# A fused transformer block: the second cross attention's queries from three half precision products

### What does this kernel compute?

```python
q = jnp.einsum('...i,hio->...ho', query, Wq)      # query: layer norm of x, 8 x 100 x 128
k = jnp.einsum('...i,hio->...ho', key, Wk)        # key: the context, 8 x 1444 x 128
...
logits = jnp.einsum('...ihj,...khj->...hik', q, k) * scale
...
probs = jax.nn.softmax(logits, axis=-1)
```

### Which lines change?

`merged_qk` is kept as a high and a low half precision part, written by ScalarE (high) and VectorE (the difference, four new subtractions of 128 x 512). The layer norm's transpose, ahead of the attention, is kept as a high and a low half precision part too: ScalarE writes the high part where it wrote `xT`, and VectorE subtracts it (one new subtraction of 128 x 800). Each head's query product becomes three half precision products that accumulate in PSUM, in place of one float32 product.

```diff
--- before.py
+++ after.py
@@ -1072,7 +1072,7 @@
 def merged_weights(core, name):
 
 
-    return {"ffn": (core.merged_qk, ("Wq", "Wk")), "expert0": (core.merged_vo, ("Wv",))}[name]
+    return {"ffn": (core.qk_high, ("Wq", "Wk")), "expert0": (core.merged_vo, ("Wv",))}[name]
 
 
 def feed_forward_phase(core, name, bias, gain, shift, gate):
@@ -1160,7 +1160,8 @@
                                                ACT.Copy)
                 ins.then_inc(sem(f"{name}_merged_ready"), 1)
             act.wait_ge(sem("xT_psum"), XT[name])
-            nc.scalar.activation(halves(core.xT[:, :], HALF), ps[:, 6:8, 0:HALF], ACT.Copy
+            dst = core.xT if name == "ffn" else core.x1_high
+            nc.scalar.activation(halves(dst[:, :], HALF), ps[:, 6:8, 0:HALF], ACT.Copy
                                  ).then_inc(sem("xT_ready"), 1)
 
         @block.vector
@@ -1175,6 +1176,20 @@
             add_gated(core, link, gate, core.xn)
             layer_norm(core, link, core.xn, core.x)
             dve.sem_inc(sem("added"), 1)
+            if name == "ffn":
+                for q in range(2):
+                    dve.wait_ge(sem("ffn_merged_ready"), q + 1)
+                    split = [t[:, 8 * q:8 * q + 8, :].rearrange("d (a r) o -> d r a o", r=2)
+                             for t in (core.qk_low, core.qk_high)]
+                    for r in range(2):
+                        nc.vector.tensor_tensor(split[0][:, r, :, :],
+                                                ps[:, 2 * q + r, :].rearrange("d (a o) -> d a o", a=4),
+                                                split[1][:, r, :, :], ALU.subtract)
+            else:
+                dve.wait_ge(sem("xT_ready"), XT[name])
+                nc.vector.tensor_tensor(halves(core.x1_low[:, :], HALF), ps[:, 6:8, 0:HALF],
+                                        halves(core.x1_high[:, :], HALF), ALU.subtract)
 
 
 def side_order_1(first, last):
@@ -1328,9 +1343,12 @@
                     pe.wait_ge(free, turn + 1)
                     if kind == "q":
                         for h in range(HC * a, HC * a + HC):
-                            ins = nc.tensor.matmul(bank[:, (h % HC) * S:(h % HC + 1) * S],
-                                                   core.merged_qk[:, UNIT * unit + h, :],
-                                                   core.xT[:, bass.ds(n * S, S)], start=True, stop=True)
+                            for k, (left, right) in enumerate(((core.qk_high, core.x1_high),
+                                                               (core.qk_low, core.x1_high),
+                                                               (core.qk_high, core.x1_low))):
+                                ins = nc.tensor.matmul(bank[:, (h % HC) * S:(h % HC + 1) * S],
+                                                       left[:, UNIT * unit + h, :], right[:, bass.ds(n * S, S)],
+                                                       start=(k == 0), stop=(k == 2), skip_group_check=True)
                     elif kind == "tr":
                         if a == 0:
                             pe.wait_ge(sem(f"x0_context_loaded{u}"), layer1_loaded(n, u))
@@ -1907,8 +1925,11 @@
         core = Core(nc, stack, dram, out)
         core.expert_parts = nc.dram_tensor("expert_parts", (NE, D, 4, FF), F16, kind="Internal").ap()
         core.router_rows = nc.dram_tensor("router_rows", (NE, NTOK), F32, kind="Internal").ap()
-        core.merged_qk = core.sb("merged_qk", [D, H, D])
+        core.qk_high = core.sb("merged_qk_high", [D, H, D], F16)
+        core.qk_low = core.sb("merged_qk_low", [D, H, D], F16)
         core.merged_vo = core.sb("merged_vo", [D, H, D])
+        core.x1_high = core.sb("x1_input_high", [D, NTOK], F16)
+        core.x1_low = core.sb("x1_input_low", [D, NTOK], F16)
         core.mask_raw = core.sb("x1_mask_raw", [S, 2, T], U8)
         core.masked = core.sb("x1_masked", [S + SHIFT, 2, T], F16)
         core.select = core.sb("x1_select", [S + SHIFT, 2, UNIT, S], F16)
```

### What did one profiled run look like?

One profiled execution on the slowest core, in us unless ns is written; L12 is line 12 of the kernel. 1 busy time (PEld: TensorE's weight loads), 2 busy tenths in 40 slices (PEclk: granted clock), 3 DMA queues, 4 the chain that ended last, 5 costly groups with the idle time before them and its releaser, 6 DMA issues. The chain is left out here.

```text
span 1364.8 us, 26622 instructions
## 1 busy us (share of the span) xinstructions
PE 1154.8 (85%) x9380; PEld 771.1 (57%) x9380; DVE 964.3 (71%) x2202; ACT 697.8 (51%) x914; POOL 487.3 (36%) x306
## 2 busy tenths in 40 slices
PE   2858788898889555589999998999999999989597
PEld 1543455565555344256666665666666667659354
DVE  5857556665466443877887887787877788858666
ACT  1222465566566422146665565666556565660386
POOL 6108122102210010044655555564555555580000
PEclk9987799999899887689999999999999999998699
DMA  6003212333112041010101001010010000002040
GB/s 116 3 2 89 73 43 60 88 86 87 33 41 75 2 83 31 1 27 2 27 1 27 1 2 28 1 27 1 2 28 1 1 1 2 1 1 64 1 158 13
DMA packets 68509, 45.35 MB, mean 33 GB/s; under 512 B 28476, under 2 KB 61716, under 8 KB 68252
## 3 DMA queue, kind: packets, MB, share of 16 engines
q1 hardware_dynamic: 66772, 42.99, 12.6%
q10 hardware_dynamic: 1608, 0.62, 0.2%
HBM read 29.25 MB, written 4.63 MB: 25 GB/s over the span
## 5 line engine op out<-in xcount | busy, mean ns | idle before, releaser
L1319 POOL TENSOR_TENSOR x_sums<-x_sums,x_probs 120x800 f32<-120x800 f32 (+1 forms) x176 | 337.4, 1917 | 242.9 <-DVE x_probs_low L1561 241.7
L1474 ACT ACTIVATE x_probs<-psum,x_boost 120x800 f32<-120x800 f32 (+1 forms) x192 | 178.0, 927 | 246.2 <-PE psum L1410 245.1
L1530 DVE CUSTOM_DVE_ANT_0 x_junk<-psum,x_masked 100x480 f16<-100x480 f32 (+1 forms) x384 | 248.6, 657 | 50.7 <-PE psum L1345 40.2
L1561 DVE TENSOR_TENSOR x_probs_low<-x_probs,x_probs_high 120x800 f16<-120x800 f32 (+1 forms) x192 | 226.7, 1181 | 18.6 <-ACT x_probs_high L1480 12.3
L947 ACT ACTIVATE x_probs<-psum 120x800 f32<-120x800 f32 (+1 forms) x192 | 156.7, 837 | 123.6 <-PE psum L871 115.8
L990 DVE TENSOR_REDUCE x_max<-psum 128x1 f32<-128x480 f32 (+1 forms) x312 | 179.3, 649 | 28.9 <-PE psum L831 26.3
L1480 ACT ACTIVATE x_probs_high<-x_probs 120x800 f16<-120x800 f32 (+1 forms) x192 | 167.1, 870 | 6.6
L1345 PE MATMUL psum<-x_context_high,x_queries_high 128*100 128x480 f16 (+1 forms) x384 | 146.0, 385 | 10.7 <-DVE x_max L1530 9.9
L1374 PE MATMUL psum<-x_probs_high,x_values_high 120*128 120x400 f16 (+1 forms) x384 | 129.2, 337 | 1.8 <-DVE x_probs_low L1561 1.8
L1374 PE MATMUL psum<-x_probs_low,x_values_high 120*128 120x400 f16 (+1 forms) x384 | 128.0, 333 | 0.0
L1374 PE MATMUL psum<-x_probs_high,x_values_low 120*128 120x400 f16 (+1 forms) x384 | 127.9, 333 | 0.0
(11 more groups left out here) (233 smaller groups left out, 1762.8 us busy)
## 6 DMA issues: line engine op xcount, KB each, us to landing
context<-in_ctx SPq DMA_DIRECT2D x16, 480.0 KB
x_keys<-x_keys_high SPq DMA_DIRECT2D x64, 90.2 KB, 2.1
x_expert<-in_L_ffn_w SPq DMA_DIRECT2D x16, 256.0 KB, 5.5
expert_parts<-x_expert_halves SPq DMA_DIRECT2D x8, 512.0 KB, 5.9
expert_weights<-expert_parts SPq DMA_DIRECT2D x8, 512.0 KB, 5.4
context<-in_ctx SPq DMA_DIRECT2D x16, 242.0 KB
x_keys<-x_keys_low SPq DMA_DIRECT2D x32, 90.2 KB, 2.1
router_weight_rows<-router_rows SPq DMA_DIRECT2D x1, 2400.0 KB, 11.8
```

Of the source, the lines that this page charges most:

```text
L1319: ins = pool.tensor_tensor(dst, dst, src, ALU.add)
L1474: nc.scalar.activation(halves(probs[0:r, s % RING, :], HALF), ps[0:r, 2 * (s % 2):2 * (s % 2) + 2, 0:HALF], ACT.Exp, bias=boost[0:r, 0:1], ...
L1530: nc.vector.tensor_tensor_reduce(junk[:, scratch, 0:w], bank[0:S, 0:w], masked[0:S, u, o:o + w], 1.0, -3.0e38, ALU.add, ALU.max, mx[:, a, ...
L1561: nc.vector.tensor_tensor(plow[0:r, s % HALF_RING, :], probs[0:r, s % RING, :], phigh[0:r, s % HALF_RING, :], ALU.subtract).then_inc(sem(" ...
```

### How fast was the old version?

| What | Value |
|---|---|
| median of 3 runs | 1363.25 us (1359.92 to 1368.44) |
| the profiled execution's own time | 1366.53 us |
| its span | 1364.8 us |
| TensorE busy, whole span | 1154.8 us (85%) |
| VectorE busy, whole span | 964.3 us (71%) |
| ScalarE busy, whole span | 697.8 us (51%) |
| GpSimd busy, whole span | 487.3 us (36%) |
| 1050 to 1165 us (inside the second cross attention): TensorE, VectorE, ScalarE | 111.60, 94.32, 70.87 of 115 us |
| the same stretch: granted TensorE clock | 0.99 of full speed |
| 545 to 562 us (start of the second cross attention): TensorE, VectorE | 3.81, 11.56 of 17 us |
| the same stretch: granted TensorE clock | 0.50 of full speed |

### What happened to the run time?

New time over old: 1.0047, so close to no change.

| Kernel | Median, us | Range, us | Ratio to the kernel before, 95% interval |
|---|---|---|---|
| before | 1364.25 (7 runs) | 1359.92 to 1369.98 | |
| after | 1371.76 (7 runs) | 1368.45 to 1374.93 | 1.0047, 1.0026 to 1.0067 |

The kernel became slower by about half a per cent. The profiled execution of the kernel after took 1371.08 us, its span is 1369.4 us against 1364.8 us.

A forecast was written before the change was run, and what follows sets the result against it. The prediction took TensorE to set the pace in the second cross attention: 7.5 us saved on query products less 1.6 us of splits, about 6 us gained, so likeliest 1357 us, range 1349 to 1366 us.

The forecast's parts named there:

- the sum: Whole kernel: 7.5 us saved over 128 heads less 1.6 us for the splits, about 6 us gained.
- A q job is paid in full on the path that sets the end: Second cross attention, 1050 to 1165 us: TensorE, busy 111.60 of 115 us, sets the pace, so query products count fully.
- longer waits for the row maxima: Second cross attention: VectorE, with 82% of the stretch, may keep back some of the 6 us gain; no size given.
- The price of a product: Query products: 45 to 58 ns per half precision product, 0.135 to 0.174 us a head against 0.217 us in float32.
- The opposite case: Query products: loads not hidden, about 0.095 us a product, 0.285 us a head; 10 us lost with splits, about 1373 us.
- The splits: Added subtractions ahead of the attention and at the feed-forward block's end: 1.6 us together, taken off the saving.
- The subtraction of 128 x 800: On the path ahead of the attention, behind the ScalarE copy of 0.84 us: about 1.1 us added.
- The four subtractions of the weights: End of the feed-forward block: about 0.75 us each, beside the transposes and the copy, may stick out by 0.5 us.

### Why was the prediction wrong?

The prediction was 1357 us, 6 us faster; the kernel took 1371.76 us against 1364.25 us, ratio 1.0047. **The main cause is where the change put the start of TensorE's loop in its program, not what it computes there.** With more instructions ahead of the loop, TensorE reaches the end of a block of its program four matmuls behind each jump back and then waits 5.49 and 4.67 us for the next block. The kernel before had one such wait of 2.17 us. Eight small matmuls put ahead of the loop removed both waits and took the kernel from 1371.76 to 1365.22 us. The kernel before, float32 products and all, took 1375.11 us once 24 small matmuls had moved its loop to the same place, and 1364.50 us with 32. So the place explains the loss; that the gain of 6 us is missing too, even with the waits gone, has a second cause, the third point below.

- **The step that failed: the sum.** It was 7.5 us saved by TensorE less 1.6 us of added splits, "about 6 us gained", and held nothing for waits that a longer program brings. The trace of the kernel before already had waits of TensorE put down to "issue" behind its jumps (a wait that ends on no engine and no transfer), one of them 2.2 us in the middle of the queries' own matmuls. What ended them was not asked.
- **The wait is long because of a transfer.** The next context, 0.88 MB, is loaded just when TensorE jumps back, and the packet of the instruction queue comes 6.9 us behind the one ahead of it, when the load has all but run out. With the load issued later, and TensorE's program untouched, it came after 3.0 us, the wait fell from 5.49 to 1.92 us and the time to 1367.57 us. Behind each long wait the granted clock stood at half, so TensorE worked for 4.6 and 5.6 us there at half its pace.
- **"A q job is paid in full on the path that sets the end": wrong.** A "q" job forms the queries of four heads. A unit's first row-maximum matmul came 0.67 us earlier, and 0.07 us of it was left by the end of the step after, because VectorE reached the unit's first row maximum only 0.07 us earlier. TensorE then waited for VectorE: 12.5 us and not 9.9 for row maxima, 4.8 us and not 1.8 for the low parts of the probabilities. Over a sequence of two units, undisturbed and at full clock, 79.88 us became 79.62 us: 0.26 us, where TensorE's work is 1.34 us shorter. With one product of three it was 79.61 us. Busy 111.60 of 115 us did not mean that a shorter TensorE shortens the chain. In whole runs, with both loops placed past the end of the block, float32 took 1364.50 us, three half precision products 1365.22 us and one product 1362.65 us, where a TensorE that sets the pace would have saved 10 us between the last two. The prediction said that longer waits for the row maxima might keep back some of the gain, and gave this no number.
- **The price of a product: right, on the good side.** It was put at 45 to 58 ns; at full clock products follow each other after 0.04 us, and a job of four heads fell from 0.87 to 0.53 us. The opposite case, a load of weights that can't hide behind such short products, was to give 1373 us. The time came near that by luck: the load does hide.
- **The splits: one right, one too high.** The subtraction of 128 x 800 was put at 1.1 us and took 0.99; the start of the attention moved by 1.03 us. The four subtractions of the weights, 2.48 us in all, ran beside the transposes and moved the next layer by 0.05 us, not 0.5.

Part of the waits' price is paid back elsewhere. From row sums to row sums, the two units with the jumps took 47.96 and 47.56 us in the profiled execution of the kernel after, and 39.53 and 41.88 us in that of the kernel with eight small matmuls: 14.1 us less. But four other units of the latter hold a stretch of 3.4 us at half clock (at 636, 756, 838 and 1001 us) that the kernel after does not have there, and took 1.7 us longer each (42.32 against 40.66 us, for one); the other way round there is one, at 1090 us. The kernel before has such stretches too, at 638, 757, 921 and 1085 us. So, in the one profiled execution of each, the kernel after goes without some of the short stretches that the others have, and this is why the measured times give back less than the waits add up to, as far as these traces show: taking the waits away was to save 15 us and saved 6.5; the later load was to save at least 7 and saved 4.2. Open: what sets these short stretches was not tried.

### What carries over to other kernels?

A wait that the profile puts down to "issue" behind a jump is a cost with an address: see how many instructions lie between the loop's start and the wait, and count what a change adds ahead of the loop, the peeled first turn included. A few cheap instructions there, or a large load moved away from the jump, can be worth more than the arithmetic (here eight of them took off 6.5 us, where the arithmetic was worth 0.26 us a sequence); a control for any change to such a kernel is the old arithmetic with the loop in the new place. An engine that is 97% busy sets the pace only if what waits for it has nothing else to end first: look at whether the engine that takes its result up starts earlier at all.

### What did the runs show of the hardware?

A program block's packet waited behind a data load: it passed at 827.0 us, 6.9 us behind the packet ahead of it, when the 0.88 MB of the context had all but run out, and with the load elsewhere 3.0 us behind it. TensorE went on 1.3 to 1.6 us behind the packet's end. The cost of the place is not monotonic: with 0, 16, 24 and 32 small matmuls ahead of its loop the same float32 kernel took 1364.25, 1373.51, 1375.11 and 1364.50 us.
